# The FFN norm weight applied to the transposed rows, double-buffered turned rows, two spare PSUM banks for the late odd tiles, and a new order of loads

**Profiler page.** How to read it: one execution, slowest core, us unless ns; L and a number is a source line. 1 busy time by engine, 2 the same in 40 slices (tenths; PEclk the granted TensorE clock), 3 DMA queues, 4 the chain that set the end, 5 groups by cost and what they waited for, 6 DMA issues and landing times.

```text
span 184.9 us, 7301 instructions
## 1 busy us (share of the span) xinstructions
PE 146.6 (79%) x3016; PEld 102.0 (55%) x3016; DVE 102.3 (55%) x304; ACT 90.7 (49%) x185; POOL 84.0 (45%) x134
## 2 busy tenths in 40 slices
PE   0019668793993986899999999998698998889784
PEld 0004544561462455476676577865585757568573
DVE  0000202340039349637978979987369777977652
ACT  0001511515445003136475299976377698978540
POOL 0000302103000009709503988789536678578892
PEclk9999999699699697599999999999879999999999
DMA  6999999979947400000000000000000000000010
GB/s 168 422 333 425 416 361 416 424 253 386 431 124 242 188 5 4 4 4 5 7 4 4 5 5 0 4 32 2 4 4 30 0 28 5 28 28 2 0 60 28
DMA packets 6848, 22.60 MB, mean 122 GB/s; under 512 B 2464, under 2 KB 4128, under 8 KB 4512
## 3 DMA queue, kind: packets, MB, share of 16 engines
q1 hardware_dynamic: 6816, 22.15, 31.7%
HBM read 21.09 MB, written 1.05 MB: 120 GB/s over the span
## 4 chain that ended last, share of the span: by engine, by line
PE 56%; issue 17%; DVE 7%; POOL 6%; DMA 4%; ACT 4%; SPq 2%; DVEq 1%; POOLq 0%; ACTq 0%
PE p_ka L605 11%; PE p_s L626 10%; PE p_qv L605 8%; PE p_f L724 5%; PE p_ka L652 5%; DMA col<-in_cols 4%; PE p_g L744 4%; PE p_g L663 3%; POOL h L384 2%; DVE glo L1143 2%; PE p_m L788 2%; PE p_m L757 1%; ACT qm L478 1%; POOL h L414 1%; PE p_m L710 1%
## 5 line engine op out<-in xcount | busy, mean ns | idle before, releaser
L605 PE MATMUL p_ka<-xt,wq 128*32 128x256 f32 x256 | 23.2, 460 | 14.9 <-DMA col<-in_cols 13.3
L338 POOL TENSOR_SCALAR vm<-qt,col 128x256 f32<-128x256 f32 x16 | 14.7, 932 | 36.7 <-DVE qt L943 28.5
L392 POOL TENSOR_TENSOR gn<-gl,lnw 128x512 f32<-128x512 f32 x16 | 20.2, 1275 | 6.2 <-ACT gl L561 4.7
L605 PEld LDWEIGHTS p_ka<-xt,wq 128*32 128x32 f32 x256 | 8.9, 126 | 24.0 <-DMA col<-in_cols 13.3
L943 DVE STREAM_TRANSPOSE qt<-p_qv 128x512 f32<-128x512 f32 x8 | 5.7, 713 | 28.6 <-PE p_qv L605 28.6
L605 PE MATMUL p_qv<-xt,wq 128*32 128x256 f32 x256 | 20.1, 412 | 0.2 <-issue 0.2
L348 POOL TENSOR_SCALAR rs<-mv 128x1 f32<-128x1 f32 x8 | 4.6, 571 | 31.7 <-DVE mv L995 31.6
L744 PE MATMUL p_g<-pr,gh 128*128 128x256 f32 x64 | 17.2, 301 | 0.5 <-DVE glo L1143 0.5
L744 PE MATMUL p_g<-pr,glo 128*128 128x256 f32 x64 | 16.3, 288 | 0.0
L626 PE MATMUL p_s<-ks,qm 32*32 32x16 f32 x1024 | 10.9, 183 | 6.2 <-ACT qm L478 3.1
L626 PEld LDWEIGHTS p_s<-ks,qm 32*32 32x32 f32 x1024 | 10.0, 108 | 9.4 <-issue 9.4
(11 more groups left out here) (151 smaller groups left out, 322.2 us busy)
## 6 DMA issues: line engine op xcount, KB each, us to landing
xt<-in_x SPq DMA_DIRECT2D x16, 1024.0 KB, 10.0
fc_raw<-in_w_fc SPq DMA_DIRECT2D x1, 1024.0 KB, 8.1
pr_raw<-in_w_proj SPq DMA_DIRECT2D x1, 1024.0 KB, 12.3
out<-res SPq DMA_DIRECT2D x8, 128.0 KB, 1.7
pk<-in_packed SPq DMA_DIRECT2D x1, 641.0 KB, 4.5
lnw<-in_ln_w SPq DMA_DIRECT2D x1, 512.0 KB, 15.6
pk<-in_packed SPq DMA_DIRECT2D x1, 289.0 KB, 8.6
wa<-in_packed SPq DMA_DIRECT2D x1, 256.0 KB, 8.7
```

What stands on the lines that cost most here:

```text
L338: last = pool.tensor_scalar(vm[t % 2][:, :, h, :].rearrange("p (b l) d -> p b l d", l=HL), vs, col[:, COL_MASK + h:COL_MASK + h + 1], None ...
L392: pool.tensor_tensor(gn[:, 512 * j:512 * j + 512], gl[t % 2][:, 512 * j:512 * j + 512], lnw[:, 512 * j:512 * j + 512], ALU.mult).then_inc( ...
L605: last = mm(bank_[32 * q:32 * q + 32, base:base + C], wq[:, which, k, l, :], xt[t % XB][:, l, k, q, :], start=(start and k == 0), stop=(st ...
```

**Timings so far.**

| | before |
|---|---|
| time, median of 3 runs | 185.65 us (184.68 to 188.21) |
| profiled execution | 187.13 us, span 184.9 us |
| PE / VectorE / ScalarE / GpSimd busy | 146.6 / 102.3 / 90.7 / 84.0 us |
| PE busy from 0 to 20 us | 5.83 us |
| PE busy from 100 to 120 us | 20.00 us |
| PE busy from 160 to 175 us, and from 175 to 185 | 12.68 us, and 6.35 us |
| DMA packets under 512 B | 2464 of 6848 |

**Task.**

```python
h = token_attention(x)                       # 64 x 256 rows of 16 heads x 16; q, k, v, softmax, output projection
h = h + feature_attention(layernorm(h))      # random-feature attention over 16 tokens of a sequence
z = layernorm(h)
g = gelu(z @ ternary(W_fc).T)                # 256 -> 1024
g = (g - mean(g)) * rsqrt(var(g) + eps) * ln_w + ln_b
h = h + g @ ternary(W_proj).T                # 1024 -> 256
```

**Modification.** GpSimd's multiplication by `ln_w` is gone. The transposes take the GELU output itself, and `ln_w`, now one value per partition after the turn, is applied by ScalarE (as the scale of the copy) and by VectorE (in the subtraction), in four instructions of 128x128 a half in place of one of 128x512. `gh` and `glo` have two buffers each. From tile 5 on, odd tiles use the banks p_qv and p_s, which the attention has left by then. `ln_w` is loaded as one row of 4 KB and turned to columns by TensorE, in place of a 512 KB copy for all partitions and a scattered load of 4-byte elements; `boc` is turned from `ba` in the same way. The loads and the program of every engine are in a new order.

```diff
-        lnw = sb("lnw", [P, HID])
+        lnw = gl[0][0:1, :]
-        gn = sb("gn", [P, HID])
-        gh = sb("gh", [P, HC, P], FR)
-        glo = sb("glo", [P, HC, P], FR)
+        lnwc = sb("lnwc", [P, HC])
+        hidden = [sb(f"hidden{i}", [P, 2, HC, P], FR) for i in range(2)]
+        gh, glo = [h[:, 0] for h in hidden], [h[:, 1] for h in hidden]
+        def hidden_bank(t, j):                                   # SPARE = 5
+            return (p_qv, p_s)[j][:, :] if t >= SPARE and t % 2 else p_f[:, j, :]
...
             def load_scale():
-                sp.dma_start(lnw[:, :], ln_w).then_inc(in_lnw, 16)
-                sp.dma_start(lnc[:, HC:2 * HC], ln_w[0:1, :].rearrange("o (m p) -> p (o m)", p=P), ...)
-                sp.dma_start(lnc[:, 0:HC], cols[:, COL_LNB:COL_LNB + HC]).then_inc(in_lnw, 16)
+                sp.dma_start(lnw, ln_w[0:1, :]).then_inc(in_lnw, 16)
...
-            load_merged(); load(0, 0); load(0, 1); load_join(); load_rest(); load_projection(); load(1, 0); load(1, 1)
-            load(2, 0); load(2, 1); load_scale(); load(3, 0); load(3, 1); load(4, 0); load(4, 1); load(5, 0)
-            load(5, 1); load(6, 0); load_widen(); load(6, 1); load_narrow(); load(7, 0); load_features(); load(7, 1)
+            load(0, 0); load_projection(); load(0, 1); load_rest(); load_merged(); load_join(); load(1, 0); load(1, 1)
+            load(2, 0); load(2, 1); load_narrow(); load(3, 0); load(3, 1); load_scale(); load(4, 0); load(4, 1)
+            load_widen(); load(5, 0); load(5, 1); load(6, 0); load(6, 1); load(7, 0); load_features(); load(7, 1)
...
-            def scale_hidden(t, j):      # GpSimd: gn = gl * lnw, 128x512
...
             def high_hidden(t, j):
                 act.wait_ge(gt_ready, 2 * t + j + 1)
-                after(act, ff_ready, t)
-                a(gh[:, 4 * j:4 * j + 4, :], p_f[:, j, :].rearrange("p (m n) -> p m n", n=P), ACT.Copy).then_inc(gh_ready, 1)
+                after(act, ff_ready, t - 1)
+                for m in range(4 * j, 4 * j + 4):
+                    last = a(gh[t % 2][:, m, :], hidden_bank(t, j)[:, P * (m % 4):P * (m % 4) + P], ACT.Copy, scale=lnwc[:, m:m + 1])
+                last.then_inc(gh_ready, 1)
...
             def widen(t, j, free=None, count=0):
+                if t == SPARE:
+                    pe.wait_ge((q_kept, c_kept)[j], TILES)
                 for k in range(KT):
                     for n, half in enumerate((z2h[t % 2], z2l[t % 2])):
-                        last = mm(p_f[:, j, :], half[:, k, :], fc[:, k, 512 * j:512 * j + 512], ...)
+                        last = mm(hidden_bank(t, j), half[:, k, :], fc[:, k, 512 * j:512 * j + 512], ...)
...
             def turn_hidden(t, j, free, count):
                 after(pe, free, count)
-                pe.wait_ge(gn_ready, 2 * t + j + 1)
                 for m in range(4 * j, 4 * j + 4):
-                    last = nc.tensor.transpose(p_f[:, j, ...], gn[:, P * m:P * m + P], idn)
+                    last = nc.tensor.transpose(hidden_bank(t, j)[...], gl[t % 2][:, P * m:P * m + P], idn)
...
+            def turn_scale():
+                pe.wait_ge(wor_kept, 1)
+                pe.wait_ge(in_lnw, 16)
+                for m in range(HC):
+                    last = nc.tensor.transpose(p_f[:, 1, 504 + m:505 + m], lnw[0:1, P * m:P * m + P], idn[0:1, 0:1])
+                last.then_inc(scale_turned, 1)
...
             def low_hidden(t, j):
                 dve.wait_ge(gh_ready, 2 * t + j + 1)
-                after(dve, ff_ready, t)
-                v.tensor_tensor(glo[:, 4 * j:4 * j + 4, :], p_f[:, j, :]..., gh[...], ALU.subtract).then_inc(glo_ready, 1)
+                after(dve, ff_ready, t - 1)
+                for m in range(4 * j, 4 * j + 4):
+                    last = v.scalar_tensor_tensor(glo[t % 2][:, m, :], hidden_bank(t, j)[...], lnwc[:, m:m + 1],
+                                                  gh[t % 2][:, m, :].bitcast(F32), ALU.mult, ALU.subtract)
+                last.then_inc(glo_ready, 1)
```

More of the change, by code:

```diff
@@ L61 @@
 XB = 4
+SPARE = 5
 EPS = 1e-5
@@ new lines, in _ @@
+            bias_h0(1); bias_h0(2); root1(4); root2(1); bias_residual(0); bias_residual(1); root3(0); bias_h0(3)
+            mask_v(7); less_mean(0); less_columns(0); root_norm(4); root1(5); bias_residual(2); root2(2); root_norm(5)
+            root3(1); bias_h0(4); root2(3); less_mean(1); root1(6); root_norm(6); less_columns(1); bias_h0(5)
+            bias_h0(6); root3(2); less_mean(2); root1(7); root3(3); root2(4); less_columns(2); less_mean(3)
+            bias_residual(3); root_norm(7); less_columns(3); root3(4); root2(5); less_mean(4); bias_h0(7)
@@ L428, in _ @@
+            bias_residual(4); less_columns(4); root2(6); bias_residual(5); bias_residual(6); root3(5); less_mean(5)
+            less_columns(5); root2(7); root3(6); less_mean(6); less_columns(6); root3(7); less_mean(7)
             bias_residual(7); less_columns(7)
@@ L557, in gelu @@
                 act.wait_ge(fc_ready, 2 * t + j + 1)
-                after(act, gn_ready, 2 * (t - 2) + j + 1)
+                after(act, gt_ready, 2 * (t - 2) + j + 1)
                 after(act, st3_ready, 2 * (t - 2) + j + 1)
                 act.wait_ge(rs2_ready, t + 1)
-                a(gl[t % 2][:, 512 * j:512 * j + 512], p_f[:, j, :], ACT.Gelu, scale=rs2[:, t % 2, 0:1]).then_inc(gl_ready, 1)
+                if t == 0 and j == 0:
+                    act.wait_ge(scale_turned, 1)
+                a(gl[t % 2][:, 512 * j:512 * j + 512], hidden_bank(t, j), ACT.Gelu, scale=rs2[:, t % 2, 0:1]).then_inc(gl_ready, 1)
             def mean_columns(t):
@@ L594, in _ @@
-            high_hidden(6, 1); gelu(7, 0); mean_columns(6); gelu(7, 1); high_hidden(7, 0); high_hidden(7, 1)
-            mean_columns(7)
+                after(act, ff_ready, t - 1)
+                if t == 0 and j == 0:
+                    act.wait_ge(lnc_split, 2)
+                for m in range(4 * j, 4 * j + 4):
+                    last = a(gh[t % 2][:, m, :], hidden_bank(t, j)[:, P * (m % 4):P * (m % 4) + P], ACT.Copy, scale=lnwc[:, m:m + 1])
+                last.then_inc(gh_ready, 1)
@@ new lines, in _ @@
+            keep_k(0); keep_q(0); keep_w2(); keep_output(); exp_scores(0); keep_k(1); keep_q(1); exp_scores(1)
+            keep_q(2); keep_k(2); keep_join(); magnitudes(0); keep_context(0); temperature(); keep_q(3); keep_k(3)
+            exp_scores(2); magnitudes(1); exp_scores(3); keep_k(4); keep_q(4); keep_context(1); exp_scores(4)
+            charge(0); keep_context(2); unit(0); keep_k(5); unit(1); keep_unit(0); keep_q(5); keep_context(3)
+            charge(1); keep_angles(0); sines(0); keep_k(6); keep_context(4); keep_powers(0); keep_q(6); keep_phi(0)
@@ new lines, in _ @@
+            charge(2); exp_scores(5); unit(2); exp_logits(0); keep_weights(0); exp_logits(1); keep_weights(1)
+            high_z2(0); unit(3); exp_scores(6); charge(3); gelu(0, 0); high_z2(1); keep_q(7); keep_context(5)
+            keep_k(7); gelu(0, 1); keep_unit(1); keep_angles(1); gelu(1, 0); sines(1); high_hidden(0, 0)
+            keep_powers(1); high_hidden(0, 1); exp_scores(7); keep_phi(1); mean_columns(0); high_hidden(1, 0)
+            charge(4); exp_logits(2); exp_logits(3); keep_context(6); unit(4); keep_weights(2); gelu(1, 1)
@@ new lines, in _ @@
+            keep_weights(3); high_z2(2); high_hidden(1, 1); unit(5); high_z2(3); charge(5); keep_context(7)
+            gelu(2, 0); keep_unit(2); mean_columns(1); gelu(2, 1); keep_angles(2); gelu(3, 0); sines(2)
+            high_hidden(2, 0); high_hidden(2, 1); unit(6); keep_powers(2); gelu(3, 1); keep_phi(2); charge(6)
+            exp_logits(4); high_hidden(3, 0); keep_weights(4); exp_logits(5); mean_columns(2); keep_weights(5)
+            charge(7); high_hidden(3, 1); high_z2(4); gelu(4, 0); high_z2(5); mean_columns(3); unit(7); gelu(4, 1)
@@ new lines, in _ @@
+            keep_unit(3); keep_angles(3); high_hidden(4, 0); sines(3); high_hidden(4, 1); keep_powers(3); gelu(5, 0)
+            keep_phi(3); gelu(5, 1); exp_logits(6); high_hidden(5, 0); keep_weights(6); exp_logits(7); mean_columns(4)
+            keep_weights(7); high_hidden(5, 1); high_z2(6); gelu(6, 0); high_z2(7); mean_columns(5); gelu(6, 1)
+            high_hidden(6, 0); gelu(7, 0); gelu(7, 1); high_hidden(6, 1); mean_columns(6); high_hidden(7, 0)
+            high_hidden(7, 1); mean_columns(7)
@@ L609, in project @@
             def project(t, l, free=None, count=0):
+                if t == 0 and l == 0:
+                    pe.wait_ge(in_qkv, 32)
                 pe.wait_ge(x_in[t % XB][l], 16 * (t // XB + 1))
@@ L721, in widen @@
                     pe.wait_ge(b3_ready, 1)
+                if t == SPARE:
+                    pe.wait_ge((q_kept, c_kept)[j], TILES)
                 for k in range(KT):
                     for n, half in enumerate((z2h[t % 2], z2l[t % 2])):
-                        last = mm(p_f[:, j, :], half[:, k, :], fc[:, k, 512 * j:512 * j + 512],
```

(97 more changed lines are left out.)

128 lines of the change are left out of this document (12 added, 116 removed).

**Effect.** New time over old: 0.942, so faster.

The changed kernel takes 175.0 us (median of 4 runs, 173.7 to 180.56) beside 186.93 us for the kernel before in the same runs (medians, ratio 0.936). By the quicker runs it is 174.4 beside 185.2 us, ratio 0.942, 95% interval 0.932 to 0.953. Runs of one kernel spread by several us with the granted clock (those of the kernel before lie between 180.34 and 192.11 us), so a mean of "the quicker runs" leaves out those over 1.5% above the fastest of their kernel, and the profiled execution after, 180.56 us with a span of 178.7 us, is one that is left out.

What follows compares the result with a forecast made beforehand. The prediction saw TensorE held at the start by loads and nearly full from 80 us on. From 185.65 us it took 7.6 (start), 2.5 (end) and 1 (GpSimd queues), giving 174.5 us, range 168.5 to 180.0.

Steps and rivals of the forecast that it cites:

- the start: Start of the kernel: TensorE's first matmul near 5.7 us instead of 13.35, 7.6 us earlier, almost all lasting to the end.
- the 3.5 us that it counts for the FFN: FFN gains in the forecast's sum: 2.5 us at the end and about 1 us from shorter GpSimd queues in the middle.
- no gain by itself: FFN: each half's chain gets 1.3 us shorter on GpSimd and up to 1.3 us longer on ScalarE and VectorE.
- Four pieces: FFN half: ScalarE 4 x 0.37 us at most in place of 0.59, VectorE 4 x 0.28 in place of 0.68.
- the strongest way to a slower kernel: FFN: fuller ScalarE becomes the bound, its added 14 us all on the chain, ending near 192 us; slower given 0.03.
- The end: FFN tail: no last two multiplications in a row on GpSimd, tile 7 not waiting for tile 6's banks; 2.5 us gained.
- shorter GpSimd queues: Middle of the kernel: shorter queues on GpSimd give about 1 us back.

**Why the prediction was right.**

The time was forecast well (174.5 us against 175.0), and the largest term, the start, was the right one. **The main cause of the result is the order of the loads**: TensorE's first matmul moved from 13.35 to 6.68 us, and with the first six loads alone put back the changed kernel's ratio to the one before was 0.976, against 0.942 with the new loads (two sets of runs), which is 0.034 x 184 = 6.3 us of some 10. Means of the quicker runs, those within 1.5% of the fastest of their kernel, price both parts (a second number is another set of runs; 183.0 and 172.6 us are single runs):

| | first six loads in the old order | in the new order |
|---|---|---|
| old FFN and old programs | 184.1 us, 183.0 us | 179.4 us |
| new FFN and new programs | 180.3 us, 180.8 us | 174.4 us, 172.6 us |

The loads give about 4.7 us with the old programs and 5.9 us or more with the new ones; all the rest of the change gives 3.8 to 5.0 us. That the sum came within 0.5 us is in part luck: of the 3.5 us that it counts for the FFN about 1 us at most is found there, and a gain ahead of the FFN that it did not count makes up for the rest.

- *The start, 7.6 us earlier, nearly all of it lasting to the end.* It was 6.67 us (13.35 less 6.68); the columns landed 5.01 us after their issue at 1.62 us, about 1 us later than the estimate (whose parts 0.7, 2.7 and 2 us make 5.4 us, not the 5.7 us that it used). With the new programs all of it lasts: with the old loads they reach the FFN at 102.8 us in the trace of a quicker run, and with the new loads, in three kernels that are altered only behind that point, at 94.9, 96.1 and 96.2 us. With the old programs less lasts: the same loads bring their FFN from 104.2 and 106.2 us to 101.3 us, 2.9 to 4.9 us.

- *GpSimd's 20 us leave the FFN, but the two other engines fill up: no gain by itself.* The outcome is right. From the first widening matmul to the end both kernels need the same time at the same granted clock: 78.7 and 78.9 us at 0.98. No trace has the old FFN at 1.00; from its 80.2 us at 0.96 and 78.7 us at 0.98 we estimate 77.2 us, beside 76.3 us for the new one, so the equality is good to about 1 us. What stands behind it is larger than a chain that is 1.3 us shorter and 1.3 us longer a half. Three kernels that share the new program order, all at a granted clock of 1.00, price it (the last was run on another chip, where the kernel before took 186.2 us beside 187.2 us):

| split of the hidden rows, in the new program order | that stretch |
|---|---|
| GpSimd multiplies ahead of the transposes, split in one piece | 82.0 us |
| as changed (with the old loads): four pieces, weight applied there | 76.3 us |
| one piece, weight left out | 72.4 us |

  In the new order the multiplication on GpSimd would cost 9.6 us (82.0 less 72.4), and the four-piece split that replaces it costs 4.0 us (76.3 less 72.4). So the move pays 5.7 us inside the new order, which the times bear out: by the quicker runs the kernel with the multiplication back on GpSimd took 179.6 us beside 174.4 us. In the old order TensorE waited only 1.2 us in all for the multiplication, against 7.1 us with it put back in the new one; no run took it out of the old order, so how much of it that order hid beyond these waits is not shown. "No gain by itself" is true of the change as a whole, not of the move.

- *Four pieces cost ScalarE 4 x 0.37 us at most, VectorE 4 x 0.28 us.* ScalarE's cost less: one copy takes 0.37 us, but four in a row end after 1.12 to 1.19 us, as they overlap. VectorE's came out at 1.11 to 1.13 us, as forecast, but by luck: one piece takes 0.34 us, not 0.28, and the overlap makes up for it. In the FFN stretch the pieces put 8.3 us on ScalarE (61.7 us busy with them, 53.4 us with one piece), not the 14 us that the strongest way to a slower kernel had counted, and of that and VectorE's part 4.0 us were on the path. The Trainium skill's page "ScalarE: Activation LUTs", in "What ACT_TABLE_LOAD costs", states that copies in a row overlap by about 93 ns and that a per-partition scale adds about 93 ns. The trace agrees roughly on the first, with an overlap of (4 x 373 - 1140) / 3 = 117 ns, and no run here shows the second by itself. The Trainium skill's page "VectorE: DVE Perf Modes", in the section on the TRN2 errata, says that each VectorE or ScalarE instruction with a source in SBUF pays a fixed extra, and advises tiles of 512 elements or more. The trace agrees in direction, though ScalarE's pieces read PSUM alone and VectorE's read PSUM and SBUF: VectorE needs 1.12 us for four pieces of 128x128 and 0.68 us for one of 128x512.

- *The end, 2.5 us, from two multiplications in a row and the freed banks.* This term was mis-sized: 1.1 us. From the start of tile 6's first GELU half to the end it was 15.6 us with the old FFN and 14.5 us with the changed one, in four traces each. The first step came nearly as forecast: tile 7's first GELU half starts 3.2 us after tile 6's, not 5.5 us (3.8 us with the banks freed and the multiplication back on GpSimd, so most of it is the banks and the new order). But from there to the end it takes 11.3 us in place of 10.1 us. The pieces are 0.9 us of that (10.4 us with one piece in this place), which the prediction had not counted here; with GpSimd back it is 12.8 us. And the first GELU half of tile 7 waited 0.26 us for the root from GpSimd, once the banks no longer held it. Lines of the timeline, tile 6 and tile 7, before and then after:

```profile
169.35 0.69 ACT L561 ACTIVATE gl<-p_f,rs 128x512 f32<-128x512 f32 x1 [0.21 <-PE p_f L724]
...
174.84 0.69 ACT L561 ACTIVATE gl<-p_f,rs 128x512 f32<-128x512 f32 x1 [0.80 <-PE p_f L724]
```

```profile
164.21 0.69 ACT L552 ACTIVATE gl<-p_f,rs 128x512 f32<-128x512 f32 x1 [0.51 <-PE p_f L722]
...
167.43 0.69 ACT L552 ACTIVATE gl<-p_qv,rs 128x512 f32<-128x512 f32 x1 [0.26 <-POOL rs L376]
```

- *About 1 us from shorter GpSimd queues.* Nothing shows it apart; at a clock of 0.98 the part of the stretch ahead of tile 6's GELU took 63.2 us before and 64.4 us after. A term that the prediction lacked stands in its place: the program orders ahead of the FFN. With the old loads the new programs reach the FFN at 104.1 and 102.8 us, against 106.2 and 104.2 us in the kernel before, about 1.7 us earlier in the mean. What moved there inside those orders was not tried step by step, so which step pays stays open, and so does where the rest of the 3.8 to 5.0 us lies.

The share of the spare banks and of the second buffer in the whole time was not tried by itself either.

**What to carry to other kernels.**

Look first at what the first instruction of the busiest engine waits for, and how many bytes the queue carries ahead of it: here 3.4 MB stood ahead of 10 KB. When work moves off an engine, price it in the program order that it will run in: the same multiplications held TensorE for 1.2 us in the old order and for 7.1 us in one laid out for their absence. And when one large instruction becomes four small ones on a path, measure the four in a row: here neither one piece's time (0.37 us) nor four times it (1.5 us) was the cost (1.14 us).

**What was not expected of the hardware.**

- Kernels that share loads and programs ahead of the FFN, and differ only behind its start, reached it at 94.9, 96.1, 96.2, 98.7 and 99.8 us, the last two being the traces of the changed kernel itself. All five began tile 4's projections at 53.3 to 54.0 us and parted before those of tile 5, which came 14.7 to 15.5 us later in the first three, and 18.4 and 19.5 us later in the last two. These are the stretches between, of the changed kernel in the order 99.8 and 98.7 us, and then of the kernel that came at 96.2 us (PE, PEld, DVE, ACT, POOL busy, granted clock, DMA):

```profile
53.40:72.90 19.50, 16.54 (x466) 10.76 (x466) 10.82 (x34) 3.10 (x8) 4.16 (x7) 0.69 0.08 30
```

```profile
53.40:71.90 18.50, 13.18 (x471) 8.81 (x470) 10.82 (x34) 3.10 (x8) 4.16 (x7) 0.93 0.13 51
```

```profile
54.00:69.20 15.20, 12.64 (x468) 8.67 (x466) 10.78 (x34) 2.87 (x8) 4.17 (x7) 0.90 0.02 7
```

  In the first TensorE was busy 3.9 us longer than in the third, at a mean granted clock of 0.69, which mixes its two levels. In the second the clock was high, but 5.3 us of the chain passed in pauses of TensorE in which it waited for nothing that the profile shows, against 2.6 us in the third. What brought these pauses and the lower clock was not found.
- The same FFN program took 76.3 us at a granted clock of 1.00, 77.6 us at 0.99 and 78.9 us at 0.98 and 0.97: a hundredth of the mean clock of a stretch went with about 1 us. For the old program, with 80.2 us at 0.96, 79.0 us at 0.97 and 78.7 and 78.5 us at 0.98, it was about 0.8 us, which is what a hundredth of 78 us makes. Comparing the FFNs without the clock beside them would have shown a gain of up to 3.9 us (80.2 less 76.3) that equal clocks do not show.
